# Fewer weight chunks in the attention steps, more in the feed-forward, and one addition put ahead of a merge

## The chip, the cores and the metric

The kernel runs on one core of a Trainium2 chip. The metric is the device time of one execution in microseconds (us). Three executions of the kernel before took 1633.73, 1627.14 and 1630.77 us; the median is 1630.77.

## The reference, cut to what matters

One decoder layer with normalization after each half, for 8 sequences of 256 tokens and 512 features, in float32. The first half is attention with 32 query heads and 8 key/value heads of 128 over a window of 64 tokens. The second half is a gated feed-forward whose three weight matrices are stored as 4-bit codes, with one scale factor for each block of 64 values.

```python
def dequant_nf4(q, absmax, shape):
    w = NF4_CODE[q.reshape(-1)]                 # one of 16 values
    w = w.reshape(-1, BLOCK) * absmax[:, None]
    return w.reshape(shape)

Wg = dequant_nf4(gate_q, gate_absmax, (M, HD))  # M = 1792, HD = 512
Wu = dequant_nf4(up_q, up_absmax, (M, HD))
Wd = dequant_nf4(down_q, down_absmax, (HD, M))
h = silu(x @ Wg.T) * (x @ Wu.T)
ffn = h @ Wd.T

x = layernorm(x + attention(x, wq, wk, wv, wo))
x = layernorm(x + ffn(x))
```

## The kernel before, in words

Every float32 product is made as three matmuls of a high and a low part (`PASSES`), so each operand is split by two engines: ScalarE writes the high part, VectorE or POOL (GpSimd) the low one. All five engines run a list of their own in program order, and semaphores hold them to each other.

**The stages.** First the values v for all tokens (line 640). Then the projection to queries and keys: 40 rounds of seven products each (Strassen-Winograd, line 665), in the text products 0 to 6 of a round. The first 32 of the 280 products stand alone; the others are woven into 57 of the 64 *steps* of the attention. A step n belongs to a key/value head and a sequence. It makes the scores (lines 680, 682), the softmax, the turning of the probabilities (700), the contexts of step n-1 (713) and the output projection of step n-2 (726). Then comes the feed-forward in 28 steps (lines 802 and 821): seven groups of hidden features, each over four blocks of 512 tokens.

**The order by hand.** A woven step has five *places* for a product; `PLACED` says which product stands at which place of which step, four or five of them in a step, 35 in eight steps. In its list every engine calls `after(p)` or `product(p)` at those places. On VectorE, `after(p)` holds the additions (`combine`, written through `add`, line 1088) that make three of the four results of a round from PSUM bank and `s_sb` into `c_sb`: C11 at product 1, C22 at product 5, C12 at product 6. C22 reads bank b, which product 3 filled, and `s_sb`, which ScalarE copies after product 4. Product 6 writes bank b again, so TensorE waits in `product` for C22:

```python
if slot == 6:
    pe.wait_ge(c_added, 3 * r + C22 + 1)
```

**The weight chunks.** The 4-bit weights are widened in 84 chunks of 256 columns. ScalarE packs the codes to bytes (`pack`) and computes eight candidates (`pair_values`, line 917); VectorE takes the bits (`take_bits`, line 1144) and chooses in three predicated copies (`merge`, line 1158); POOL multiplies with the scale factors and splits (`scale`, line 1386); SP stores the chunk (`park`). Chunks below `MID` are made in woven steps, those of `MID_STEPS`, one in each: ScalarE's eight candidates at places 2 and 3, VectorE's merge after place 3 and its bits after place 4, POOL's `scale` in the next step after place 0. `MID` is 35, at the steps n from 2 to 56 with n % 3 != 1, without those about the switch. The other 49 are made in the feed-forward, two or three in each of its first 22 steps (`ffn_chunks`).

**The switch.** Rounds 0 to 19 work on the first half of the tokens, 20 to 39 on the second. In steps 23 and 24, `switch_x` replaces each of the seven factors after the last product that reads it. The new factors are loaded by SP (`load_xs`, line 441) into the buffer that holds a chunk's candidates (`pair_value_mid`), so the first of these loads waits until the last chunk ahead of the switch is scaled.

**In the feed-forward** VectorE's step is: the product of gate and up for column c = 0 (`hid_f`, line 1325), the first chunk, `hid_f` for c = 1, two low parts, the other chunks, then four additions of the results of the step before to `acc` (line 1088). TensorE wants those four banks again two thirds into the next step, for line 821.

Of the kernel before, what the change touches and what calls it, by code (L numbers as in the profile page):

```python
# [60 lines left out]
SLOTS = 7  # L61
BANK_OF = dict(zip(range(SLOTS), "acabaab"))

C11, C22, C12, C21 = range(4)
# [13 lines left out]
STEPS = G * B  # L78
# [10 lines left out]
PLACED = {}  # L89
# [2 lines left out]
    PLACED.update(zip([(n_, i_) for i_ in ((0, 1, 3, 4)[:len(todo_)] if len(todo_) < 5 else PLACES)], todo_))  # L92


def busy(n):

    return (n, 0) in PLACED
# [11 lines left out]

FFN_STEPS = MG * TB  # L110
SWITCH_STEPS = [n_ for n_, i_ in PLACED if SLOTS * SWITCH - 1 <= PLACED[n_, i_] <= SLOTS * (SWITCH + 1)]
MID_STEPS = [n_ for n_ in range(2, STEPS) if busy(n_) and n_ % 3 != 1 and not min(SWITCH_STEPS) <= n_ <= max(SWITCH_STEPS) + 1]
MID_CHUNK = {n_: f_ for f_, n_ in enumerate(MID_STEPS)}
MID = len(MID_STEPS)
LATE_STEPS = 22
# [17 lines left out]
def decoder_layer(nc, x, xT, w_units, w_v, w_o, codes, absmax, masks, identity, out):  # L133
    ctx = ExitStack()
    with ctx:
# [210 lines left out]
        def _(sp):  # L346
# [38 lines left out]
            def load_codes(f):  # L385
                ck = Chunk(f)
                if ck.before("code"):
                    sp.wait_ge(packed, f - ck.before("code") + 1)
                sp.dma_start(ck.buffer("code")[:, :], codes[f]).then_inc(ck.turn(ck.code_sem)[0], 16)
# [9 lines left out]
            def park(f):  # L399
                ck = Chunk(f)  # L400
                sp.wait_ge(w_split_ready, f + 1)
                sp.dma_start(parked[:, :, f * CW:(f + 1) * CW], ck.buffer("split")[:, :, :]).then_inc(ck.turn(ck.parked)[0], 16)

            def mid_chunk(f):
                if f > 0:
                    park(f - 1)
                    load_absmax(f)
# [21 lines left out]
            def load_xs(slot):  # L429
                if slot >= 2:  # L430
                    sp.wait_ge(xc_lo, 2 * SLOTS + slot - 1)
                if slot == 0:

                    sp.wait_ge(w_split_ready, sum(n < min(SWITCH_STEPS) for n in MID_STEPS))
                what = X_SECOND[slot]
# [138 lines left out]
            for n in range(STEPS):  # L574
                gq, b = divmod(n, BPT)
                for place in PLACES:
                    if place == 1:
                        if n in MID_STEPS[:-1]:
                            load_codes(MID_CHUNK[n] + 1)
# [4 lines left out]
                    if place == 2:  # L584
                        if n in MID_STEPS:
                            mid_chunk(MID_CHUNK[n])
                        elif n == MID_STEPS[-1] + 1:
                            park(MID - 1)
# [494 lines left out]
        def _(dve):  # L1083
# [3 lines left out]
            def add(dst, a, b):  # L1087
                return nc.vector.tensor_tensor(dst, a, b, ALU.add)  # L1088
# [18 lines left out]
            def switch_x(slot):  # L1107
                dve.wait_ge(xc_hi, 2 * SLOTS + slot + 1)
                hi, lo = (xc[:, slot, s, :, :].rearrange("p k n -> p (k n)") for s in (HI, LO))
                low(lo, xs[:, slot % 2, :], hi).then_inc(xc_lo, 1)  # L1110

            def split_w(r, slot):
                dve.wait_ge(wc_hi, SLOTS * r + slot + 1)
                low(wc_part(slot, LO), w_factor(r, slot), wc_part(slot, HI)).then_inc(wc_lo, 1)

            def combine(r, quad, kept, copies):

                dve.wait_ge(s_copied, 3 * r + copies)
                if r > 0:
                    dve.wait_ge(c_stored[quad], 16 * r)  # L1120
                add(c_sb[:, quad, :], W_BANK["c" if quad == C11 else "b"], s_sb[:, kept, :]).then_inc(c_added, 1)

            def after(p):

                r, slot = divmod(p, SLOTS)
                if slot == 1:
                    dve.wait_ge(product_done, p + 1)
                    combine(r, C11, 0, 1)
                if slot == 5:
                    combine(r, C22, 0, 3)  # L1130
                if slot == 6:
                    dve.wait_ge(product_done, p + 1)
                    combine(r, C12, 1, 2)
                if r + 1 < R and slot - 1 in BY_DVE:
                    split_w(r + 1, slot - 1)
                if r == SWITCH:
                    switch_x(slot)
# [48 lines left out]
            def split_probs(n):  # L1186
                for bp in range(2):
                    dve.wait_ge(pt_hi, 2 * n + bp + 1)
                    low(pt_parts[:, LO, bp, :], turn_bank(n, bp), pt_parts[:, HI, bp, :]).then_inc(pt_lo, 1)
# [34 lines left out]
            def norm(t):  # L1224
                return nc.vector.tensor_scalar(acc_tile(t), acc_tile(t), mean_var[:, t, 0:1], rstd[:, t:t + 1],
                                               ALU.subtract, ALU.mult)
# [33 lines left out]
            for n in range(STEPS + 2):  # L1260
                def placed(place):
                    if (n, place) in PLACED:
                        after(PLACED[n, place])

                if 0 <= n - 1 < STEPS:
                    split_probs(n - 1)
                if n < STEPS:
                    softmax_max(n, 1)
                    invert_sum(n, 0)
                placed(0)  # L1270
                if 0 <= n - 2:
                    add_y(n - 2, 0)
                placed(1)
                if n < STEPS:
                    invert_sum(n, 1)
                if busy(n):
                    if 0 <= n - 1:
                        split_context(n - 1, range(2))
                    placed(2)
                    softmax_max(n + 1, 0)  # L1280
                    placed(3)
                    if n in MID_STEPS:
                        merge(MID_CHUNK[n])
                    if 0 <= n - 2:
                        add_y(n - 2, 1)
                    placed(4)
                    if n in MID_STEPS and MID_CHUNK[n] + 1 < MID:
                        take_bits(MID_CHUNK[n] + 1)
                else:
                    if n - 1 < STEPS:  # L1290
                        split_context(n - 1, range(1))
                    if n + 1 < STEPS:
                        softmax_max(n + 1, 0)
                    if n == STEPS - 1:
                        dve.wait_ge(acc0_loaded, 32)
                        invert_std(0)
                        for t in range(4):
                            norm(t).then_inc(x1_normed, 1)
                    if n >= STEPS:
                        for t in range(4 * (n - STEPS), 4 * (n - STEPS) + 4):  # L1300
                            split_x1(t)
                    add_y(n - 2, 1)
                    if n - 1 < STEPS:
                        split_context(n - 1, range(1, 2))
                if 0 <= n - 2 and (n - 2) // BPT % G == G - 1:
                    batch_stats(n - 2)
                if n == STEPS:
                    for t in range(4, 8):
                        norm(t).then_inc(x1_normed, 1)
                if n == STEPS - 8:  # L1310
                    variances(0)
# [263 lines left out]
```

## Time and profile before

| | us |
|---|---|
| executions, lowest to highest | 1627.14 to 1633.73 |
| median of three | 1630.77 |
| the profiled execution, its own time | 1625.93 |
| its span, first to last instruction | 1624.1 |
| TensorE busy (share of the span) | 1567.5 (97%) |
| VectorE busy | 1196.3 (74%) |
| ScalarE busy | 1006.5 (62%) |
| POOL busy | 940.6 (58%) |
| granted TensorE clock, mean | 0.995 of full speed |

The span is one execution on the chip. A row of the trace gives start, duration, engine and line of one or several instructions, and in brackets how long the engine stood idle before them and what ended that. PE is TensorE, DVE is VectorE, ACT is ScalarE, SPq is the queue of SP's transfers. The profile puts a wait for several semaphores down to the one that came last.

### The profile page before, as it was taken

To read this page: it belongs to the slowest core of one execution; us is meant where nothing else is said; L and a number is where in the kernel's file an instruction comes from. 1 tells how busy PE (TensorE), PEld (TensorE's weight loads), DVE (VectorE), ACT (ScalarE), POOL (GpSimd) and SP (SyncE) were. 2 spreads that over 40 slices of the span, in tenths; PEclk is the share of its full clock that TensorE was granted. 3 is DMA by queue.
4 is the path that set the end of the run, shared out by engine and by line. 5 is a ranking of instruction groups with operands and counts; after the bars stand their busy time and mean duration, and the time that the engine had idled before them with its cause. 6 is when DMAs were issued, how large, how long until landed. Compare 5 with 4: busy or idle time off the path is not lost.

```text
span 1624.1 us, 25775 instructions
## 1 busy us (share of the span) xinstructions
PE 1567.5 (97%) x7792; PEld 1318.0 (81%) x7792; DVE 1196.3 (74%) x2787; ACT 1006.5 (62%) x2952; POOL 940.6 (58%) x982
## 2 busy tenths in 40 slices
PE   8988999999999999999999999999999999999997
PEld 6877888888888787878888888787888888888886
DVE  5524887888787888777888787787877777776536
ACT  5435777767766777776777767676555555554322
POOL 2347786877776787677877787664033333343212
PEclk9999999999999999999999999999999999999999
DMA  8886555554656555665555555465143341433202
GB/s 296 307 286 213 171 163 168 162 175 144 182 155 202 178 185 153 210 207 179 156 163 171 162 181 156 120 193 168 37 147 123 96 163 57 157 124 104 98 1 104
DMA packets 174170, 260.52 MB, mean 160 GB/s; under 512 B 15568, under 2 KB 132432, under 8 KB 174032
## 3 DMA queue, kind: packets, MB, share of 16 engines
q1 hardware_dynamic: 174032, 258.86, 50.6%
q8 instruction: 64, 1.05, 0.3%
q14 instruction: 74, 0.61, 0.1%
HBM read 169.67 MB, written 89.13 MB: 159 GB/s over the span
## 4 chain that ended last, share of the span: by engine, by line
PE 72%; DVE 12%; ACT 5%; issue 4%; POOL 4%; DMA 3%; SPq 0%; DVEq 0%; ACTq 0%; POOLq 0%
PE ps L802 19%; PE ps L665 17%; PE ps L726 14%; PE ps L821 9%; PE ps L713 4%; DVE pair_value_mid L1158 3%; PE ps L680 3%; PE ps L640 2%; PE ps L700 2%; ACT pair_value_mid L917 2%; PE ps L682 1%; DVE probs L1173 1%; DVE pt_parts L1085 1%; DMA x_raw<-xT 1%; DVE code_bits_mid L1144 1%
## 5 line engine op out<-in xcount | busy, mean ns | idle before, releaser
L665 PE MATMUL ps<-xc,wc 128*128 128x512 f32 x1680 | 437.7, 399 | 30.2 <-DVE c_sb L1088 19.0
L665 PEld LDWEIGHTS ps<-xc,wc 128*128 128x128 f32 x1680 | 305.9, 189 | 96.5 <-issue 33.5
L726 PE MATMUL ps<-wo_parts,o_parts 128*128 128x512 f32 x1536 | 372.8, 391 | 7.3 <-issue 7.2
L726 PEld LDWEIGHTS ps<-wo_parts,o_parts 128*128 128x128 f32 x1536 | 287.2, 188 | 70.9 <-issue 9.8
L802 PE MATMUL ps<-x_parts,ffn_w 128*128 128x512 f32 x1344 | 309.6, 389 | 0.0
L802 PEld LDWEIGHTS ps<-x_parts,ffn_w 128*128 128x128 f32 x1344 | 252.1, 188 | 52.3
L948 ACT ACTIVATE probs<-probs,neg_max 128x128 f32<-128x128 f32 x512 | 198.8, 393 | 100.8 <-DVE neg_max L1178 100.8
L1386 POOL TENSOR_TENSOR wo_parts<-wo_raw,wo_parts 128x512 fp32r<-128x512 f32 x64 | 95.3, 1489 | 162.9 <-ACT wo_parts L832 162.9
L1386 POOL TENSOR_TENSOR q_parts<-qk_raw,q_parts 128x512 fp32r<-128x512 f32 x128 | 177.5, 1392 | 17.7 <-ACT q_parts L832 17.5
L1088 DVE TENSOR_TENSOR acc<-ps,acc 128x512 f32<-128x512 f32 x240 | 157.6, 681 | 40.5 <-PE ps L726 37.3
L1386 POOL TENSOR_TENSOR pair_value_late<-pair_value_late,absmax_sb_late 128x256 f32<-128x256 f32 x49 | 37.4, 763 | 252.7 <-DVE pair_value_late L1158 252.7
L1386 POOL TENSOR_TENSOR probs<-probs,row_inv 128x512 f32<-128x512 f32 x128 | 135.6, 1063 | 51.8 <-DVE row_inv L1184 51.7
L821 PE MATMUL ps<-ffn_w,hid 128*128 128x512 f32 x672 | 156.7, 389 | 0.0
L1158 DVE COPY_PREDICATED pair_value_mid<-code_bits_mid,pair_value_mid 128x1024 f32<-128x1024 uint8 (+2 forms) x105 | 135.5, 1291 | 25.0 <-ACT pair_value_mid L917 22.4
L1052 ACT ACTIVATE silu_g<-ps 128x512 f32<-128x512 f32 x56 | 33.5, 598 | 193.9 <-PE ps L802 193.9
L821 PEld LDWEIGHTS ps<-ffn_w,hid 128*128 128x128 f32 x672 | 126.1, 188 | 26.2
L680 PE MATMUL ps<-k_parts,q_parts 128*128 128x256 f32 x512 | 130.7, 333 | 1.7 <-DVE row_max L1173 1.6
L1158 DVE COPY_PREDICATED pair_value_late<-code_bits_late,pair_value_late 128x1024 f32<-128x1024 uint8 x147 | 129.1, 878 | 3.4
L1085 DVE TENSOR_TENSOR o_parts<-ps,o_parts 128x512 fp32r<-128x512 f32 x128 | 84.4, 688 | 60.3 <-ACT o_parts L832 60.1
L917 ACT ACTIVATE pair_value_late<-code_bits_late 128x256 f32<-128x256 uint8 x392 | 124.9, 403 | 2.5 <-DVE code_bits_late L1144 2.5
L1173 DVE CUSTOM_DVE_ANT_0 probs<-ps,probs 128x128 f32<-128x128 f32 x512 | 118.3, 288 | 4.4
L682 PE MATMUL ps<-k_parts,q_parts 128*128 128x128 f32 x512 | 114.3, 223 | 0.0
(81 smaller groups left out, 2714.1 us busy)
## 6 DMA issues: line engine op xcount, KB each, us to landing
qk_scr<-c_sb SPq DMA_DIRECT2D x160, 256.0 KB, 3.5
qk_raw<-qk_scr SPq DMA_DIRECT2D x64, 640.0 KB, 4.3
v_parts<-v_scr SPq DMA_DIRECT2D x192, 128.0 KB, 2.9
ffn_w<-ffn_parts SPq DMA_DIRECT2D x21, 1024.0 KB, 8.3
w_raw<-w_units SPq DMA_DIRECT2D x40, 512.0 KB, 5.1
v_scr<-v_stage SPq DMA_DIRECT2D x32, 512.0 KB, 5.0
wo_raw<-w_o SPq DMA_DIRECT2D x64, 256.0 KB, 3.8
ffn_parts<-w_split_late SPq DMA_DIRECT2D x49, 256.0 KB, 2.8
```

The source lines that it names most:

```text
L665: mm = nc.tensor.matmul(to, wc[:, slot, s, k, :], xc[:, slot, m, k, :], start=(slot in (0, 1, 3) and k == 0 and n == 0), stop=(k == 1 and ...
L680: nc.tensor.matmul(score[:, j, :, :], q_parts[:, HI, c, j, :], k_parts[n % 2][:, :, ws:ws + P], start=True, stop=False)
L682: mm = nc.tensor.matmul(score[:, j, 0, :], q_parts[:, LO, c, j, :], k_parts[n % 2][:, HI, ws:ws + P], start=False, stop=True)
L726: mm = nc.tensor.matmul(Y, o_half(n, tt)[:, s, h, :], wo_parts[:, (HQ * gq + h) % WO_RING, m, :], start=(h == 0 and k == 0), stop=(h == HQ ...
L802: mm = nc.tensor.matmul(GU[2 * c + kind], w[:, st_, i, col:col + P], xp[tb // 2][:, mv, k, (tb % 2) * 512:(tb % 2) * 512 + 512], start=(k ...
L821: mm = nc.tensor.matmul(DOWN[tt], hid[(s - 1) % 2][:, st_, c, tt * P:(tt + 1) * P], w[:, mv, 4 + c, :], start=(c == 0 and n == 0), stop=(c ...
L917: pair = nc.scalar.activation(ck.buffer("pair")[:, k, :], ck.buffer("bits")[:, 0, :], ACT.Copy, bias=base, scale=slope)
L948: e = nc.scalar.activation(at_, at_, ACT.Exp, bias=neg_max[:, c, j:j + 1], scale=SCALE, accum_out=row_sum[:, c, j:j + 1])
L1088: return nc.vector.tensor_tensor(dst, a, b, ALU.add)
L1158: nc.vector.copy_predicated(view[:, :, 0, :], ck.buffer("bits")[:, level:level + 1, :].broadcast_to([P, 8 >> level, CW]), view[:, :, 1 << ...
L1173: m = nc.vector.tensor_tensor_reduce(out=tile, in0=score[:, j, 0, :], in1=tile, scale=1.0, scalar=-3.4e38, op0=ALU.add, op1=ALU.max, accum ...
L1386: return nc.gpsimd.tensor_tensor(dst, a, b, op)
```

## The change

Two edits. The table of merge steps takes every even step in place of two in three. These are 2 to 22 and 26 to 56, so that `MID` becomes 27 and the feed-forward makes 57 chunks, two or three a step in its first 22 steps: 13 steps of three in place of 5, and four times two such steps in a row. And where product 5 stands at place 4 (steps 6, 14, 22, 30, 38, 46 and 54), VectorE makes C22 after place 3, ahead of the chunk's merge.

```diff
@@ -92,6 +92,10 @@
+EARLY = {p_: p_ // SLOTS for (n_, i_), p_ in PLACED.items() if i_ == 4 and p_ % SLOTS == 5}
@@ -109,7 +113,7 @@
-MID_STEPS = [n_ for n_ in range(2, STEPS) if busy(n_) and n_ % 3 != 1 and not min(SWITCH_STEPS) <= n_ <= max(SWITCH_STEPS) + 1]
+MID_STEPS = [n_ for n_ in range(2, STEPS) if busy(n_) and n_ % 2 == 0 and not min(SWITCH_STEPS) <= n_ <= max(SWITCH_STEPS) + 1]
 MID_CHUNK = {n_: f_ for f_, n_ in enumerate(MID_STEPS)}
 MID = len(MID_STEPS)
@@ -1126,7 +1130,7 @@
-                if slot == 5:
+                if slot == 5 and p not in EARLY:
                     combine(r, C22, 0, 3)
@@ -1279,6 +1283,9 @@
                     placed(3)
+                    if PLACED.get((n, 4)) in EARLY:
+                        combine(EARLY[PLACED[n, 4]], C22, 0, 3)
                     if n in MID_STEPS:
                         merge(MID_CHUNK[n])
```

How the order moves (line numbers behind the edits are higher by 4 to 7 in the changed kernel; a name in brackets is a semaphore that is waited for):

On VectorE, the end of step 6 and the beginning of step 7. Before, C22 (the row with `c_stored1,s_copied`) stands behind the three levels of the merge and an addition to `acc`:

```order
L1178 TENSOR_SCALAR neg_max<-row_max 128x4 [waits max_found]
L1158 COPY_PREDICATED pair_value_mid<-code_bits_mid,pair_value_mid 128x4x256 [waits pairs_ready]
L1158 COPY_PREDICATED pair_value_mid<-code_bits_mid,pair_value_mid 128x2x256 [waits merged]
L1158 COPY_PREDICATED pair_value_mid<-code_bits_mid,pair_value_mid 128x256 [waits merged]
L1088 TENSOR_TENSOR acc<-ps,acc 128x512 [waits acc_loaded0,y_done]
L1088 TENSOR_TENSOR c_sb<-ps,s_sb 128x512 [waits c_stored1,s_copied]
L1144 TENSOR_TENSOR code_bits_mid<-code_u_mid,bit_of 128x256 [waits merged,packed]
L1085 TENSOR_TENSOR pt_parts<-ps,pt_parts 128x512 [waits pt_hi] x2
```

And in the changed kernel:

```order
L1182 TENSOR_SCALAR neg_max<-row_max 128x4 [waits max_found]
L1092 TENSOR_TENSOR c_sb<-ps,s_sb 128x512 [waits c_stored1,s_copied]
L1162 COPY_PREDICATED pair_value_mid<-code_bits_mid,pair_value_mid 128x4x256 [waits pairs_ready]
L1162 COPY_PREDICATED pair_value_mid<-code_bits_mid,pair_value_mid 128x2x256 [waits merged]
L1162 COPY_PREDICATED pair_value_mid<-code_bits_mid,pair_value_mid 128x256 [waits merged]
L1092 TENSOR_TENSOR acc<-ps,acc 128x512 [waits acc_loaded0,y_done]
L1148 TENSOR_TENSOR code_bits_mid<-code_u_mid,bit_of 128x256 [waits merged,packed]
L1089 TENSOR_TENSOR pt_parts<-ps,pt_parts 128x512 [waits pt_hi] x2
```

C22 has moved ahead of the merge; nothing else of this step has.

On POOL, the last `scale` ahead of the switch. Before, it is the first thing but the splits of q in step 22, a whole step ahead of the splits of step 23:

```order
L1386 TENSOR_TENSOR q_parts<-qk_raw,q_parts 128x512 [waits qk_hi] x2
L1386 TENSOR_TENSOR pair_value_mid<-pair_value_mid,absmax_sb_mid 128x256 [waits mid_parked,mid_absmax,merged]
L1386 TENSOR_TENSOR w_split_mid<-pair_value_mid,absmax_sb_mid 128x256
L1386 TENSOR_TENSOR w_split_mid<-pair_value_mid,w_split_mid 128x256 [waits scaled]
L1386 TENSOR_TENSOR probs<-probs,row_inv 128x512 [waits inv_ready]
L1386 TENSOR_TENSOR w_raw<-w_raw,w_tmp 128x256 [waits wc_lo,s_made]
```

And in the changed kernel, in step 23:

```order
L1393 TENSOR_TENSOR k_parts<-qk_raw,k_parts 128x256 [waits qk_hi]
L1393 TENSOR_TENSOR q_parts<-qk_raw,q_parts 128x512 [waits qk_hi]
L1393 TENSOR_TENSOR wc<-w_raw,wc 128x256 [waits wc_hi]
L1393 TENSOR_TENSOR q_parts<-qk_raw,q_parts 128x512 [waits qk_hi]
L1393 TENSOR_TENSOR wc<-w_raw,wc 128x256 [waits wc_hi]
L1393 TENSOR_TENSOR pair_value_mid<-pair_value_mid,absmax_sb_mid 128x256 [waits mid_parked,mid_absmax,merged]
L1393 TENSOR_TENSOR w_split_mid<-pair_value_mid,absmax_sb_mid 128x256
L1393 TENSOR_TENSOR w_split_mid<-pair_value_mid,w_split_mid 128x256 [waits scaled]
L1393 TENSOR_TENSOR probs<-probs,row_inv 128x512 [waits inv_ready]
```

The chunk ahead of the switch is scaled a step later, behind the splits of step 23.

On VectorE in step 5 of the feed-forward (counted from 0), from the second `hid_f` on. Before, one more chunk follows, then the additions:

```order
L1325 TENSOR_TENSOR hid_f<-ps,silu_g 128x512 [waits hid_lo,silu_done]
L1085 TENSOR_TENSOR hid<-hid_f,hid 128x512 [waits hid_hi] x2
L1144 TENSOR_TENSOR code_bits_late<-code_u_late,bit_of 128x256 [waits merged,packed]
L1158 COPY_PREDICATED pair_value_late<-code_bits_late,pair_value_late 128x4x256 [waits pairs_ready]
L1158 COPY_PREDICATED pair_value_late<-code_bits_late,pair_value_late 128x2x256 [waits merged]
L1158 COPY_PREDICATED pair_value_late<-code_bits_late,pair_value_late 128x256 [waits merged]
L1088 TENSOR_TENSOR acc<-ps,acc 128x512 [waits down_done] x4
```

In the changed kernel the four rows from the bits to the last level of the merge stand there twice, at lines 1148 and 1162, and then come the same additions:

```order
L1148 TENSOR_TENSOR code_bits_late<-code_u_late,bit_of 128x256 [waits merged,packed]
L1162 COPY_PREDICATED pair_value_late<-code_bits_late,pair_value_late 128x4x256 [waits pairs_ready]
L1162 COPY_PREDICATED pair_value_late<-code_bits_late,pair_value_late 128x2x256 [waits merged]
L1162 COPY_PREDICATED pair_value_late<-code_bits_late,pair_value_late 128x256 [waits merged]
L1092 TENSOR_TENSOR acc<-ps,acc 128x512 [waits down_done] x4
```

A third chunk has come between the low parts and the additions of this step.

## Rows read from the trace of the kernel before

**Rows 1.** Busy time, share of the span and instructions of each engine.
```profile
PE 1567.5 (97%) x7792; PEld 1318.0 (81%) x7792; DVE 1196.3 (74%) x2787; ACT 1006.5 (62%) x2952; POOL 940.6 (58%) x982
```

**Rows 2.** Waits: engine, line, what for; us in total, times, longest us.
```profile
PE ps L665 <- DVE c_sb L1088: 19.0, 16, 2.8
```

**Rows 3.** Stretches: all, steps 2, 8, 29, 7, 15, 33, 27, 21, 23-24, ..., feed-forward.
```profile
core 0: us, PE busy (x) PEld busy (x) DVE busy (x) ACT busy (x) POOL busy (x), PEclk, DMA share, GB/s
172.50:1050.64 878.14, 853.38 (x4500) 725.50 (x4501) 703.65 (x1866) 640.40 (x1982) 669.02 (x696) 1.00 0.57 171
172.50:189.82 17.32, 16.89 (x87) 14.07 (x88) 12.59 (x35) 14.44 (x45) 12.50 (x14) 1.00 0.64 200
271.64:286.74 15.10, 15.10 (x84) 12.97 (x83) 11.40 (x31) 12.54 (x40) 8.54 (x10) 1.00 0.51 156
608.70:625.14 16.44, 16.44 (x90) 14.09 (x89) 11.30 (x31) 13.40 (x42) 11.33 (x13) 1.00 0.61 185
252.32:271.64 19.32, 16.61 (x90) 14.15 (x89) 14.59 (x38) 11.32 (x35) 16.81 (x18) 1.00 0.56 166
382.34:400.58 18.24, 16.61 (x90) 14.15 (x89) 15.64 (x38) 13.39 (x43) 14.02 (x16) 1.00 0.60 188
676.31:691.39 15.08, 15.08 (x85) 12.97 (x83) 13.89 (x39) 11.99 (x41) 12.77 (x14) 1.00 0.74 229
577.77:593.60 15.83, 15.48 (x85) 12.95 (x82) 13.75 (x36) 12.51 (x42) 11.56 (x12) 1.00 0.46 140
479.17:496.21 17.04, 16.68 (x91) 14.15 (x89) 14.41 (x36) 13.16 (x42) 15.18 (x17) 1.00 0.57 177
511.31:546.23 34.92, 32.23 (x172) 27.06 (x170) 27.17 (x70) 26.24 (x70) 21.06 (x21) 1.00 0.77 243
644.12:648.12 4.00, 4.00 (x11) 3.17 (x12) 3.97 (x9) 0.58 (x3) 3.97 (x5) 0.57 0.78 172
1153.39:1512.43 359.04, 359.04 (x1602) 297.74 (x1601) 270.24 (x388) 192.58 (x538) 124.30 (x141) 1.00 0.35 115
```

**Rows 4.** TensorE in order of time, product 6 in steps 7 and 31.
```profile
256.15 1.62 PE L665 MATMUL ps<-xc,wc 128*128 128x512 f32 x6 [2.71 <-DVE c_sb L1088]
...
644.12 2.85 PE L665 MATMUL ps<-xc,wc 128*128 128x512 f32 x6 [2.76 <-DVE c_sb L1088]
```

**Rows 5.** VectorE in order of time, from the merge of step 6 on.
```profile
250.90 3.92 DVE L1158 COPY_PREDICATED pair_value_mid<-code_bits_mid,pair_value_mid 128x1024 f32<-128x1024 uint8 x3 [0.66 <-ACT pair_value_mid L917]
...
255.32 0.68 DVE L1088 TENSOR_TENSOR c_sb<-ps,s_sb 128x512 f32<-128x512 f32 x1
...
256.83 1.27 DVE L1085 TENSOR_TENSOR pt_parts<-ps,pt_parts 128x512 fp32r<-128x512 f32 x2
```

**Rows 6.** TensorE in order of time, the contexts in step 7.
```profile
261.69 1.56 PE L713 MATMUL ps<-pt_parts,v_parts 128*128 128x512 f32 x9
```

**Rows 7.** POOL (a scale's end, steps 15 and 22) and SP (first load, step 23).
```profile
389.18 0.75 POOL L1386 TENSOR_TENSOR w_split_mid<-pair_value_mid,w_split_mid 128x256 fp32r<-128x256 f32 x1
...
502.10 0.74 POOL L1386 TENSOR_TENSOR w_split_mid<-pair_value_mid,w_split_mid 128x256 fp32r<-128x256 f32 x1
...
516.38 1.04 SPq L441 DMA_DIRECT2D pair_value_mid<-xT  x2
```

**Rows 8.** Feed-forward, a step with three chunks: VectorE, POOL and the chain of waits.
```profile
1232.62 0.42 DVE L1144 TENSOR_TENSOR code_bits_late<-code_u_late,bit_of 128x256 int32<-128x256 int32 x1 [1.52 <-ACT code_u_late L832]
1232.96 2.62 DVE L1158 COPY_PREDICATED pair_value_late<-code_bits_late,pair_value_late 128x1024 f32<-128x1024 uint8 x3
1235.98 0.70 DVE L1144 TENSOR_TENSOR code_bits_late<-code_u_late,bit_of 128x256 int32<-128x256 int32 x1 [0.40 <-ACT code_u_late L832]
1236.60 3.52 DVE L1158 COPY_PREDICATED pair_value_late<-code_bits_late,pair_value_late 128x1024 f32<-128x1024 uint8 x3
1240.01 2.47 DVE L1088 TENSOR_TENSOR acc<-ps,acc 128x512 f32<-128x512 f32 x4
...
1237.35 1.67 POOL L1386 TENSOR_TENSOR w_split_late<-pair_value_late,w_split_late 128x256 fp32r<-128x256 f32 x1
...
1244.00 5.44 PE ps L821 x24
```

## The prediction

> **What bounds the kernel now.** Read the busy times first [rows 1]: TensorE is busy in 97% of the span, VectorE in 74%. Only TensorE can set the end, so the question is where its missing time lies. The waits of TensorE on others name one operand above all: the products of line 665 waited 19.0 us, in 16 pieces of up to 2.8 us, for VectorE's writes of c_sb at line 1088 [rows 2].
>
> Then the busy time by stretches, cut at the first score matmul of each woven step [rows 3]. Steps 2 to 55 take 878.14 us. A step with four products that is held up by nothing takes 15.10 us (step 8), one with five 16.44 us (step 29). Among the 54 steps 33 have four products and 21 five: 33 x 15.10 + 21 x 16.44 = 843.54 us. The excess, **34.60 us**, is all that any change to these steps can win. In the feed-forward the last row shows TensorE busy for 359.04 of 359.04 us over 22 steps of 16.32 us: nothing to win there, and something to lose.
>
> The excess has a pattern. A chunk is merged in two steps of three. The first of the two steps comes after a step without a merge and is clean (steps 8 and 29 are such). Steps after one merge, by their place in the eight-step cycle of products: step 33 (products 1, 2, 3, 4 of a round, counted from 0) 15.08 us, so nothing over; step 27 (3, 4, 5, 6) 15.83, 0.73 over; step 21 (4, 5, 6, 0, 1) 17.04, 0.60 over; step 15 (6, 0, 1, 2, 3) 18.24, 1.80 over, with TensorE idle for 18.24 - 16.61 = 1.63. Steps after two merges are worse, as step 7 with 19.32, 2.88 over [rows 3].
>
> The large stalls are one event. Before product 6 TensorE stands for 2.7 us in steps 7, 31 and 55 (two of the three shown) [rows 4], and for the 1.63 us in step 15 and again in 39. Product 6 overwrites bank b, which VectorE must first have added into the second result, C22. VectorE's timeline shows why the sum is late: the merge runs from 250.90 for 3.92 us, and only at 255.32, behind one more addition, comes the addition to c_sb [rows 5]; product 6 starts at 256.15. C22 needs only the copy made after product 4, so it had been ready ahead of the merge. In step 31 the clock also fell after the gap: granted 0.57 of full speed on average over the next 4 us, so largely 1.2 GHz [rows 3], and six matmuls took 2.85 us in place of 1.62 [rows 4].
>
> **The change, term by term.**
>
> *C22 ahead of the merge* (steps 6, 14, 22, 30, 38, 46, 54, all of them merge steps now). The addition takes 0.68 us, in the time in which VectorE waited 0.66 us for ScalarE's values before the merge [rows 5]; the merge starts as before, and at place 4 one instruction is gone. The wait of product 6 ends before it is reached. Next late would be pt_parts, which the contexts of step 7 need: on VectorE it ended 258.10 - 252.32 = 5.78 us into the step, and contexts start, without the gap, at 261.69 - 252.32 - 2.71 = 6.66 [rows 5, 6]. So 0.9 us is left, and after a single merge more. I take what step 15 has beyond its gap, 18.24 - 16.44 - 1.63 = 0.17 us, for each of steps 7, 15, 31, 39, 47, 55: **1.0 us**. From above it is bounded by the whole gap of 1.63.
>
> *One merge in every second step.* Even steps now follow a step without a merge: clean, as steps 8 and 29. Odd steps all follow one merge, and I give them the rows above: seven steps like 27 (3, 11, ... 51) at 0.73, **5.1 us**; seven like 21 (5, 13, ... 53) at 0.60, **4.2 us**; those like 33, nothing. Bounds: nothing, as VectorE now gets a step without a merge each time; or double.
>
> *The switch of token half, steps 23 and 24.* They take 34.92 us against 31.54, 3.38 over [rows 3], with no merge in step 22. Now step 22 has one, and its chunk is scaled on POOL in step 23 (before, the last chunk was scaled in step 22, by 502.84 [rows 7]). The load of the second half's first factor waits for that, since it overwrites the chunk's values. It was issued at 516.38, 5.07 us into step 23, behind a store on SP [rows 7]. In step 15, at the same place of the cycle, the scale ends 389.93 - 382.34 = 7.59 us into the step [rows 3, 7]; less part of that step's gap, some 7.2. So the load comes 2.2 us later, and I let all of it count: 3.4 + 2.2 = **5.6 us**. Bounds: 3.4, where the store on SP ends last anyway, and twice the delay, 7.8. Behind this wait on SP stand the loads of v and of the next weights, which are wanted a step later or more.
>
> *Step 2* keeps its 0.88 us [rows 3]. Rest: 1.0 + 5.1 + 4.2 + 5.6 + 0.9 = 16.8 us. **Gain in the woven steps: 34.6 - 16.8 = 17.8 us.**
>
> *Eight chunks more in the feed-forward.* 57 in 22 steps in place of 49: 13 steps of three in place of 5, four times two in a row. A chunk costs VectorE 0.42 us of bits and 2.62 of merge when POOL rests, and 0.70 + 3.52 when POOL scales the chunk before it [rows 8]. VectorE is busy for 270.24 of the 359.04 us [rows 3]; eight more at 3.04 to 4.22 make 295 to 304, 82 to 85%. What hides them is that nothing urgent stands behind the merges but the four additions to acc. In a step of three they start at 1240.01, the first is done some 0.7 us later, and TensorE wants its bank at 1244.00 [rows 8]: 3.3 us to spare. In a second step of three in a row VectorE comes in about 1 us later, which leaves about 2.3 us. So this term is **0**. Without that cover each chunk would cost up to its 4.22 us, 34 us for eight, so bounds 0 and 34; I take 0, since five steps of three cost nothing before. Codes, scale factors and stores of the eight chunks move with them on SP, 64 KB to 256 KB each, and the load of a group's weights stays a whole step or more ahead.
>
> For a merge beside POOL's work the rows show 3.52 us against 2.62, and one of POOL's operations 1.67 us in it [rows 8]. The Trainium skill (SBUF — State Buffer, "SBUF: two separate sides") says that a VectorE operation with two inputs in SBUF and a GpSimd operation lock a shared pair of ports, and that whoever comes second waits for the whole instruction. By that rule a thicker feed-forward makes every merge a slow one; it speaks against the change, and is the fourth rival below.
>
> **Sum.** The profiled execution took 1625.93 us (span 1624.1), 0.3% under the median of the runs, 1630.77. 1625.93 - 17.8 = 1608.1, a ratio of 0.989; on the median this makes **1613 us**.
>
> **The rivals.**
>
> 1. *The odd steps come out clean too* (12%). For it: each comes after one merge and a recovered step, with less load of its own. Against: steps 27 and 21 had also just one merge before them. The excess left would be 0.9 + 3.4: gain 30.3, time 1600.
>
> 2. *The stall changes its name* (12%): product 6 no longer waits for C22, but the contexts behind it wait for pt_parts, as VectorE's merge is as long as before. For it: only 0.9 us to spare in step 7. Price: the 1.63 us of step 15 stays in six steps, 9.8 us; gain 8.0, time 1623.
>
> 3. *The switch loses more* (10%): the late load meets ScalarE's queue in order, and six factors follow in two buffers. With 8 us in place of 2.2, the gain is 12, time 1619.
>
> 4. *VectorE becomes the bound of the feed-forward* (8%). If every chunk costs 4.22 us, the 49 old ones add at most 49 x 1.18 = 58 us and eight new ones 34: 270 + 58 + 34 = 362 us in 359. It decides once VectorE's work and its waits for ScalarE's packed codes (1.52 us before a bits row [rows 8]) exceed 16.32 us a step. With one such wait in each of 22 steps, 362 + 33 = 395, so 36 us more: **1649 us, slower** (4%). If only the second steps of three fall behind, 2.5 us in each of four, the gain shrinks to 8: 1623 (4%). Against it: TensorE never waited there, and most merges of the second chunk met an idle POOL.
>
> That the change does not do what it says is excluded: the order shows 27 and 57 chunks, and C22 ahead of the merge.
>
> **How the numbers follow.** Forecast 58%, rivals as above. About 0.5%, 8 us, is what a measurement of this kernel can tell from no change. Faster by more: the forecast, rivals 1 and 3, and part of rival 2, 58 + 12 + 10 + 5 = 85%. Within: the rest of rival 2 and the small form of rival 4, 11%. Slower: 4%. The range takes in the forecast's bounds (odd steps nearly clean, 1603; doubled residues, 1622) and rival 3: 1602 to 1622.
>
> **What would show it.** In the profile after: line 665's waits for c_sb fall from 19 us to about 5, with no gap over 1.6 us before product 6; odd steps at 15.8 and 17.0, even ones at 15.1 and 16.4; the load at the switch some 7 us into step 23; lines 802 and 821 still without idle time; VectorE busier late, idler early. A feed-forward longer than 16.32 us a step, or step 7 still near 18 us, would prove it wrong.

## The result, and the profile after

The changed kernel takes 1621.87 us (median of five, 1619.56 to 1623.91), the kernel before, timed beside it, 1628.12 us: a ratio of **0.9954 [0.9931, 0.9976]**, or 6.2 us less. The forecast was 17.8 us less. The profiled execution took 1623.91 us, its span is 1622.0 us. In the changed kernel the lines of before stand four to seven lower: 665 is 669, 802 and 821 are 806 and 825, 1088 is 1092.

Busy times, from the page of the changed kernel, answering to [rows 1]:

```profile
PE 1570.7 (97%) x7792; PEld 1320.5 (81%) x7792; DVE 1191.9 (73%) x2787; ACT 1008.0 (62%) x2952; POOL 941.6 (58%) x982
```

They hardly moved, and show neither the gain nor where the rest of it went. The waits do (engine, line, what for; us in total, times, longest), answering to [rows 2]:

```profile
PE ps L669 <- DVE c_sb L1092: 8.9, 15, 0.9
PE ps L825 <- DVE acc L1092: 4.2, 2, 3.5
ACT code_u_late L836 <- DMA code_sb_late<-codes: 16.3, 4, 5.2
```

TensorE's wait for `c_sb` fell from 19.0 us to 8.9, not to the 5 of the forecast, and no piece is over 0.9. The second row is new: in the feed-forward TensorE never waited before, and now it waits for VectorE's additions. The third row leads to its root, as shown below: ScalarE waits for codes.

The stretches, answering to [rows 3]: all of steps 2 to 55, then steps 3, 5, 7, 8, then 23 and 24, and the feed-forward to the end of the span:

```profile
core 0: us, PE busy (x) PEld busy (x) DVE busy (x) ACT busy (x) POOL busy (x), PEclk, DMA share, GB/s
174.78:1039.85 865.07, 852.07 (x4500) 726.02 (x4501) 669.03 (x1834) 618.59 (x1910) 644.35 (x672) 1.00 0.56 169
192.24:208.80 16.56, 15.53 (x85) 12.95 (x82) 13.37 (x36) 9.85 (x33) 14.01 (x15) 1.00 0.37 111
223.88:240.99 17.11, 16.73 (x91) 14.13 (x88) 13.23 (x36) 10.41 (x33) 15.20 (x17) 1.00 0.50 155
256.06:272.53 16.47, 16.47 (x91) 14.10 (x89) 12.74 (x37) 10.22 (x34) 15.78 (x17) 1.00 0.61 177
272.53:287.60 15.07, 15.07 (x84) 12.95 (x82) 11.38 (x31) 12.53 (x40) 8.52 (x10) 1.00 0.51 158
509.83:547.39 37.56, 34.84 (x172) 29.31 (x170) 30.20 (x73) 25.94 (x70) 25.94 (x25) 0.91 0.70 217
1144.41:1622.00 477.59, 463.12 (x2049) 382.37 (x2047) 358.93 (x527) 239.04 (x645) 169.41 (x177) 0.99 0.33 112
```

The woven steps went from 878.14 to 865.07 us: 13.1 won. The feed-forward and what follows took 1624.1 - 1153.39 = 470.7 us before and takes 477.6 now: 6.9 lost. 13.1 - 6.9 = 6.2 us, as much as the medians differ by. (The two spans differ by 2.1 us only: in the profiled execution after, the stretches ahead of step 2 and between the woven steps and the feed-forward were 4.1 us longer, two places that the change does not touch.)

**Where the woven gain fell short.** Step 7 is clean (16.47), as are 15, 31, 39, 47 and 55, and the even steps but 2 and 24. Step 5 has 0.67 over, near the 0.60 of the forecast. But step 3 and its six likes (11, 19, ... 51) have 16.56 - 15.10 = 1.46 over, where I had 0.73. VectorE, GpSimd and TensorE in order of time in step 19, which is one of them:

```profile
458.70 0.91 DVE L1182 TENSOR_SCALAR neg_max<-row_max 128x4 f32<-128x4 f32 x1
459.53 0.68 DVE L1092 TENSOR_TENSOR c_sb<-ps,s_sb 128x512 f32<-128x512 f32 x1
...
458.30 1.29 POOL L1393 TENSOR_TENSOR wo_parts<-wo_raw,wo_parts 128x512 fp32r<-128x512 f32 x1 [1.75 <-ACT wo_parts L836]
...
460.36 1.63 PE L669 MATMUL ps<-xc,wc 128*128 128x512 f32 x6 [0.88 <-DVE c_sb L1092]
```

An instruction on 128x4 numbers that takes 0.17 us elsewhere takes 0.91 here and ends at 459.61, 0.02 us behind GpSimd's split (459.59). The sum of C22 stands right behind it. In a step without a merge ScalarE has no candidates to compute and comes to the output weights sooner: 11.5 us into step 19 of before, which has no merge, against 13.7 in its steps 3 and 27, which have one. GpSimd's split follows and falls on neg_max: 0.90 us in that step 19, 0.17 in 3 and 27. My model, step 27 of before, was itself a merge step.

**Where the 6.9 us of the feed-forward went.** From SP's queue to TensorE, in order of time:

```profile
1249.91 1.90 SPq L520 DMA_DIRECT2D ffn_w<-ffn_parts  x3
1251.86 1.54 SPq L393 DMA_DIRECT2D code_sb_late<-codes  x1
...
1263.81 0.42 ACT L836 ACTIVATE code_u_late<-code_sb_late 128x256 uint8<-128x256 uint8 x1 [5.23 <-DMA code_sb_late<-codes]
...
1264.25 0.43 DVE L1148 TENSOR_TENSOR code_bits_late<-code_u_late,bit_of 128x256 int32<-128x256 int32 x1 [6.86 <-ACT code_u_late L836]
...
1268.24 3.44 DVE L1162 COPY_PREDICATED pair_value_late<-code_bits_late,pair_value_late 128x1024 f32<-128x1024 uint8 x3
1271.57 2.48 DVE L1092 TENSOR_TENSOR acc<-ps,acc 128x512 f32<-128x512 f32 x4
...
1272.40 7.29 PE L825 MATMUL ps<-ffn_w,hid 128*128 128x512 f32 x24 [3.51 <-DVE acc L1092]
```

and the same load in the chain of waits, with its time from issue to landing:

```profile
1251.86 11.93 DMA code_sb_late<-codes
```

Read upwards: TensorE stands 3.51 us for acc; the additions are late behind two merges; the merges behind bits for which VectorE was idle 6.86 us; the bits behind a pack for which ScalarE was idle 5.23; the pack behind a load of 128 KB that took 11.93 us, where the median of its kind is 2.9. That load was issued right behind three of 1 MB, the next group's weights. The same happens at 1186.69 (11.56 us) and costs TensorE 0.69. After the gap of 3.51 us the granted clock fell to 0.77, and the row of 24 matmuls took 7.29 us, against 5.60 for the same row in steps without a gap. 0.69 + 3.51 + 1.69 = 5.9 of the 6.9. Measured by the starts of these rows, TensorE loses 1.2 us about the first place, 5.4 about the second and 0.2 later.

### The profile page after: what moved, and what is told of

Its sections match the earlier page's. It is cut to its first block, busy times and chain, and to the rows that moved or that the text cites. A ratio compares the mean times of both kernels' runs of the same rounds, so it can differ in the third digit from the quotient of the medians.

```text
span 1622.0 us, 25768 instructions
## 1 busy us (share of the span) xinstructions
PE 1570.7 (97%) x7792; PEld 1320.5 (81%) x7792; DVE 1191.9 (73%) x2787; ACT 1008.0 (62%) x2952; POOL 941.6 (58%) x982
## 4 chain that ended last, share of the span: by engine, by line
PE 71%; DVE 14%; ACT 4%; DMA 4%; issue 4%; POOL 2%; SPq 1%; DVEq 0%; ACTq 0%; POOLq 0%
PE ps L669 19%; PE ps L730 15%; PE ps L806 14%; PE ps L825 7%; PE ps L717 4%; PE ps L684 4%; PE ps L644 4%; DVE pair_value_mid L1162 3%; PE ps L704 2%; DVE pair_value_late L1162 2%; PE ps L686 1%; DMA code_sb_late<-codes 1%; DVE probs L1177 1%; DVE pt_parts L1089 1%; DVE acc L1092 1%
## 5 line engine op out<-in xcount | busy, mean ns | idle before, releaser
L1393 POOL TENSOR_TENSOR q_parts<-qk_raw,q_parts 128x512 fp32r<-128x512 f32 x128 | 173.8, 1364 | 25.2 <-ACT q_parts L836 25.1
L1393 POOL TENSOR_TENSOR pair_value_late<-pair_value_late,absmax_sb_late 128x256 f32<-128x256 f32 x57 | 42.1, 738 | 235.6 <-DVE pair_value_late L1162 235.6
L1162 DVE COPY_PREDICATED pair_value_late<-code_bits_late,pair_value_late 128x1024 f32<-128x1024 uint8 x171 | 157.4, 920 | 4.0
L921 ACT ACTIVATE pair_value_late<-code_bits_late 128x256 f32<-128x256 uint8 x456 | 145.6, 403 | 21.5 <-POOL w_split_late L1393 15.0
L1092 DVE TENSOR_TENSOR c_sb<-ps,s_sb 128x512 f32<-128x512 f32 x120 | 81.9, 682 | 50.7 <-PE ps L669 41.2
L1162 DVE COPY_PREDICATED pair_value_mid<-code_bits_mid,pair_value_mid 128x1024 f32<-128x1024 uint8 (+2 forms) x81 | 105.0, 1297 | 18.0 <-ACT pair_value_mid L921 16.2
```

The lines of the kernel that those rows point to most:

```text
L921: pair = nc.scalar.activation(ck.buffer("pair")[:, k, :], ck.buffer("bits")[:, 0, :], ACT.Copy, bias=base, scale=slope)
L1162: nc.vector.copy_predicated(view[:, :, 0, :], ck.buffer("bits")[:, level:level + 1, :].broadcast_to([P, 8 >> level, CW]), view[:, :, 1 << ...
L1393: return nc.gpsimd.tensor_tensor(dst, a, b, op)
```

## The experiments

Ten kernels, with 4 to 12 executions each. They ran in three groups on three chips, each group with the kernel before beside it, and the ratios are to that: 1630.86 us for the first four (thin only to GpSimd waits), 1629.72 for sum moved, thirds, all three and the last, 1628.06 for weights between and the one with 35 woven. So medians of different groups compare to 2 or 3 us only; the last two columns, in us from each one's profile, say more.

| run | us, median | ratio to before | steps 2 to 55 | feed-forward |
|---|---|---|---|---|
| before | 1628.12 | 1 | 878.1 | 470.7 |
| changed | 1621.87 | 0.9954 [0.9931, 0.9976] | 865.1 | 477.6 |
| thin only | 1634.11 | 1.0025 [1.0009, 1.0040] | 877.5 | 477.2 |
| early only | 1615.89 | 0.9914 [0.9890, 0.9938] | 868.3 | 470.7 |
| codes ahead | 1613.44 | 0.9906 [0.9883, 0.9930] | 865.5 | 470.8 |
| GpSimd waits | 1613.94 | 0.9904 [0.9879, 0.9928] | 859.6 | 476.0 |
| sum moved | 1609.99 | 0.9872 [0.9850, 0.9894] | 852.5 | 476.0 |
| thirds | 1694.04 | 1.0392 [1.0367, 1.0417] | 863.7 | 550 |
| weights between | 1615.51 | 0.9915 [0.9897, 0.9932] | 864.6 | 470.7 |
| all three | 1604.17 | 0.9842 [0.9817, 0.9868] | 853.1 | 470.7 |
| all three, 35 woven | 1612.52 | 0.9897 [0.9880, 0.9915] | 860.8 | 470.8 |
| **all three, no merge in 22** | **1601.81** | **0.9825 [0.9799, 0.9851]** | 850.0 | 470.7 |

### One part of the change at a time

```diff
-EARLY = {p_: p_ // SLOTS for (n_, i_), p_ in PLACED.items() if i_ == 4 and p_ % SLOTS == 5}
+EARLY = {}
```

> The merges thinned to every second step, 27 chunks, but C22's sum back behind the merge. My theory: product 6 in steps 7, 15, 31, 39, 47, 55 again waits for C22 behind one merge, as in step 15 of the kernel before (18.24 us against the 16.47 of the changed kernel): 6 x 1.77 = 10.6 us more than the changed kernel, so about 1632.5 us, slower than before by some 4 us; the feed-forward as long as in the changed kernel (477.6 us). Rival: with single merges the place of C22 is worth only the 0.17 us that steps 7 and so on had over in the forecast; then 1623 us.

```diff
-MID_STEPS = [n_ for n_ in range(2, STEPS) if busy(n_) and n_ % 2 == 0 and not min(SWITCH_STEPS) <= n_ <= max(SWITCH_STEPS) + 1]
+MID_STEPS = [n_ for n_ in range(2, STEPS) if busy(n_) and n_ % 3 != 1 and not min(SWITCH_STEPS) <= n_ <= max(SWITCH_STEPS) + 1]
```

> C22's sum ahead of the merge, but the merges in two steps of three as before (35 chunks woven, 49 in the feed-forward). My theory: the gaps of before ahead of product 6 (2.71, 1.63, 2.76, 1.63, 2.73 us in steps 7, 15, 31, 39, 55, and some 3 us of low clock behind two of them) go, up to 0.9 us left in steps 7, 31, 55; gain 11 to 14 us, and the feed-forward keeps its 470.7 us: 1614 to 1618 us, so better than the whole change. Rival: after two merges the stall only moves to the contexts (pt_parts), steps 7, 31, 55 stay near 19 us: 1624 us.

Both came out by my theory. Thinning alone leaves steps 7, 15, 31, 39 and 47 at 18.24 to 18.26 us (55 at 19.87) and still pays for the feed-forward: 1634.11 us, slower than before by 0.25%. The earlier sum alone wins 9.8 us in the woven steps, loses nothing in the feed-forward, and at 1615.89 us **beats the whole change**. So thinning, as the change does it, buys 868.3 - 865.1 = 3.2 us and costs 6.9.

With two merges ahead, steps 7, 31 and 55 keep the 0.9 us of the theory (17.4 us). What waits there is not the contexts, as the forecast and the rival had it, but the output projection. VectorE and TensorE in step 7 of the run with the earlier sum alone:

```profile
255.82 0.68 DVE L1092 TENSOR_TENSOR acc<-ps,acc 128x512 f32<-128x512 f32 x1
257.24 1.27 DVE L1089 TENSOR_TENSOR pt_parts<-ps,pt_parts 128x512 fp32r<-128x512 f32 x2
...
256.60 3.00 PE L730 MATMUL ps<-wo_parts,o_parts 128*128 128x512 f32 x12 [0.66 <-issue]
...
260.80 1.44 PE L717 MATMUL ps<-pt_parts,v_parts 128*128 128x512 f32 x8
```

The profile names no releaser for the 0.66 us. In the kernel `project_out` waits there for the addition to acc behind the merge (`y_added`), which ends at 256.50, 0.10 us before the projection starts. pt_parts ends at 258.51, 2.3 us ahead of the contexts. In the changed kernel, with one merge, the addition ends at 258.05 and the projection starts at 258.46: 0.4 us to spare.

### The codes behind the weights

```diff
-            late = expansion("_late", st, 2, 2, 2, 3, 3)
+            late = expansion("_late", st, 2, 3, 2, 3, 3)
...
+                if f + 3 < CHUNKS:
+                    load_codes(f + 3)
                 if f + 2 < CHUNKS:
-                    load_codes(f + 2)
                     load_absmax(f + 2)
...
+            load_codes(MID + 2)
```

> The changed kernel with three buffers for the late chunks' codes, each load issued one chunk earlier. Theory (the codes' load stands behind the 3 MB of a group's weights and lands 11.6 to 11.9 us after its issue): with a chunk more in hand ScalarE no longer waits for it, line 825 no longer waits for acc, the feed-forward falls from 477.6 to about 470.7 us, the time by 6.9 to some 1615 us. Rival (two steps of three chunks in a row are too much for VectorE whatever the load does): the waits for acc (0.69 and 3.51 us) and the 477.6 us stay, 1622 us.

The feed-forward in this run's stretches:

```profile
1140.49:1611.30 470.81, 460.53 (x2049) 381.44 (x2047) 359.24 (x527) 238.88 (x645) 168.60 (x177) 0.99 0.34 113
```

Back to 470.8 us (the median fell by 8.4 us, for 6.9 expected), with the same steps of three chunks in a row and VectorE as busy as in the changed kernel (359.24 against 358.93): VectorE was not overloaded, it was kept waiting. The slowest load of codes still took 11.8 us, but ScalarE's waits for codes fell from 16.3 us to 1.3, and its waits for GpSimd behind them, 15.0 us in the changed kernel, to 3.6. But a third buffer also moves loads to other times, so I went for the bytes themselves, with two buffers:

```diff
+                if tb in (2, 3) and mg + 1 < MG:
+                    load_ffn(mg + 1, [tb - 1])
                 if tb == 1 and mg + 1 < MG:
...
-                    load_ffn(mg + 1)
+                    load_ffn(mg + 1, [0])
```

> The changed kernel with a group's 3 MB of weights issued as 1 MB in each of three steps, in place of three at once; codes in two buffers as before. Theory (codes land late because 3 MB stand ahead of them): delay falls to about 3 us behind 1 MB, so codes land some 6 us after their issue, the waits of line 825 for acc go, feed-forward 471 us, about 1615 us. Rival (not the bytes ahead, but the third buffer itself gave the gain of the run with three code buffers, by taking codes ahead of steps that are short of time anyway): waits stay, 1621 us.

Neither was right: 1694 us, with 67.0 us of waits for weights at line 806 (808 in this kernel). SP and TensorE in order of time at the first of five:

```profile
1209.70 0.61 SPq L520 DMA_DIRECT2D ffn_w<-ffn_parts  x1
...
1218.06 7.18 PE L808 MATMUL ps<-x_parts,ffn_w 128*128 128x512 f32 x20 [16.10 <-DMA ffn_w<-ffn_parts]
```

TensorE was ready at 1201.96; the last third was issued at 1209.70. On SP it stood behind the stores and loads of its step's chunks, which wait for GpSimd until the step is over. ScalarE never waited for codes here, but with such stalls in TensorE everything else has time, so the run settles nothing about them. It shows only that SP's place in its list may lag the step by half a step. Then with the thirds put between the chunks of one step:

```diff
+                rest = [1, 2] if tb == 2 and mg + 1 < MG else []
                 for f in ffn_chunks(s):
                     late_chunk(f)
+                    if rest:
+                        load_ffn(mg + 1, [rest.pop(0)])
+                for part in rest:
+                    load_ffn(mg + 1, [part])
...
-                    load_ffn(mg + 1)
+                    load_ffn(mg + 1, [0])
```

> The changed kernel, codes in two buffers, with the 3 MB of a group's weights issued 1 MB at a time: the first where all three stood, the others behind the first and the second chunk's issues of the next step (two chunks earlier than the last third in the run with thirds over three steps, where that third was issued some 6 us after TensorE wanted it). Theory (what made the codes late is the bytes ahead of them): each load of codes has at most 1 MB ahead, ScalarE does not wait for codes, no wait for acc at line 825 nor for weights at line 806, feed-forward 471 us, 1615 us. Rival 1 (only a third buffer helps): waits for acc stay, 1621 us. Rival 2 (the last third still comes late): waits for weights at line 806, over 1625 us.

The waits for codes, their time from issue to landing, and the feed-forward of this run:

```profile
ACT code_u_late L841 <- DMA code_sb_late<-codes: 2.4, 2, 1.3
...
DMA to landing us min/median/max: 2.0/3.0/8.2
...
1142.67:1613.40 470.73, 460.53 (x2049) 381.44 (x2047) 358.87 (x527) 238.74 (x645) 168.29 (x177) 0.99 0.35 113
```

1615.51 us and 470.7 in the feed-forward, with the slowest load of codes at 8.2 us in place of 11.9: the order on one queue alone takes the loss away. The cause is shown from two sides.

### The sum behind neg_max

```diff
+                if n % 8 == 3 and busy(n):
+                    pool.wait_ge(neg_max_ready, 2 * (n + 1) + 1)
                 if n in WO_STEPS:
                     split_wo(*WO_STEPS[n])
```

> The changed kernel with GpSimd waiting, in the busy steps 3, 11, ... 51, for VectorE's neg_max of the next step before its split of the output weights. Theory (neg_max takes 0.91 us in place of 0.17 because it meets GpSimd's 1.29 us split): neg_max 0.17 us there, these steps fall from 16.56 to about 15.8 us, 7 x 0.74 = 5.2 us less, 1617 us. Rival (the sum of C22 is late in these steps for another reason, and neg_max's length is only in the shade of it): steps stay at 16.56 us, 1622 us.

VectorE and GpSimd in order of time in step 19 of this run, and the step's stretch:

```profile
455.15 0.17 DVE L1182 TENSOR_SCALAR neg_max<-row_max 128x4 f32<-128x4 f32 x1
455.23 0.69 DVE L1092 TENSOR_TENSOR c_sb<-ps,s_sb 128x512 f32<-128x512 f32 x1
...
455.40 1.29 POOL L1393 TENSOR_TENSOR wo_parts<-wo_raw,wo_parts 128x512 fp32r<-128x512 f32 x1 [2.40 <-DVE neg_max L1182]
```

```profile
442.50:458.32 15.82, 15.53 (x84) 12.95 (x83) 12.72 (x36) 9.86 (x33) 13.01 (x14) 1.00 0.39 117
```

The theory holds: neg_max 0.17, the steps 15.82. The seven are worth 5.2 us; the woven steps won 5.4. The median fell by 7.9 us, more than that; the profile gives 1.6 us more in the feed-forward, which still has its waits, and I leave the rest open. Another way to the same wait is to put the sum ahead of what makes it late, here in steps 5, 13, ... and 3, 11, ...:

```diff
+MOVED = {p_: p_ // SLOTS for (n_, i_), p_ in PLACED.items()
+         if p_ % SLOTS == 5 and (i_ == 1 and n_ % 8 == 5 or i_ == 3 and n_ % 8 == 3)}
...
-                if slot == 5 and p not in EARLY:
+                if slot == 5 and p not in EARLY and p not in MOVED:
...
                 placed(0)
+                if PLACED.get((n, 1)) in MOVED:
+                    combine(MOVED[PLACED[n, 1]], C22, 0, 3)
                 if 0 <= n - 2:
                     add_y(n - 2, 0)
...
                     placed(2)
+                    if PLACED.get((n, 3)) in MOVED:
+                        combine(MOVED[PLACED[n, 3]], C22, 0, 3)
                     softmax_max(n + 1, 0)
```

> The changed kernel with C22's sum one work item earlier also in the two other kinds of odd step: in steps 5, 13, ... 53 ahead of the first addition to acc, in steps 3, 11, ... 51 ahead of the next step's row maxima. Theory (what is left over in odd steps is the wait of product 6 for C22, whatever makes VectorE late): steps 5, 13, ... fall from 17.08 to about 16.5 us, steps 3, 11, ... from 16.56 to about 15.6, though neg_max still takes 0.9 us there; 7 x 0.6 + 7 x 1.0 = 11 us, so about 1611 us. Rival (the row maxima or acc, now 0.7 us later, become the wait): half of it or less, 1617 us or more.

Steps 3 and 5 of this run:

```profile
188.76:204.18 15.42, 15.24 (x84) 13.03 (x83) 12.77 (x36) 9.86 (x33) 13.28 (x14) 1.00 0.39 120
219.28:235.70 16.42, 16.42 (x90) 14.08 (x89) 13.19 (x36) 10.40 (x33) 15.16 (x17) 1.00 0.52 162
```

Step 5 is clean, step 3 has 0.3 over, and the woven steps fall by 12.6 us. In step 19 neg_max now takes 0.33 us: it comes later, meets only the end of the split, and ends with it again (452.59 and 452.56).

### Together, and the rest of the forecast

The run with all three has the edits of codes ahead, GpSimd waits and sum moved.

> Three code buffers, GpSimd's wait for neg_max, and C22's sum earlier in all odd steps that reach product 6, together. If the three losses are separate: 6.9 from the feed-forward, 7 x 1.3 from steps 3, 11, ..., 7 x 0.6 from steps 5, 13, ...: 20 us under the changed kernel, 1602 us. If C22's earlier place makes GpSimd's wait worthless: 1604 us. If VectorE is merely late elsewhere: 1609 us.

1604.17 us. Beside the sum moved alone only the feed-forward is shorter (470.7 for 476.0); the woven steps are the same (853.1 for 852.5). So GpSimd's wait is worth nothing once the sum is early, the second of the three guesses. Then back to 35 woven chunks (the one edit on MID_STEPS, as above):

> As the run with all three parts, but merges in two steps of three again (35 chunks woven, 49 in the feed-forward). It asks what the thinning is worth once C22 is early, codes come ahead and GpSimd waits. If my reading is right, steps after two merges keep a late pt_parts: 7, 31, 55 at 17.4 (0.9 over), 13 and 37 some 1.2 over, 10 and 34 some 0.5 to 4.5 over, 49 at 15.9: together 7 to 10 us more than with 27 chunks, and the feed-forward no shorter: 1611 to 1614 us. Rival (thinning is worth nothing once C22 is early): 1604 us as with 27 chunks.

8.35 us more in the medians, 7.7 in the woven steps: with the three other edits in, thinning is worth that and costs the feed-forward nothing. It lies in the steps after two merges, but not at pt_parts, as I had expected. Steps 7, 31 and 55 (17.4) make 2.7 us of it, 13 and 37 (17.7 and 17.6) 2.4, and step 34 (19.6 for 16.4) alone 3.2, where product 6 stands 2.73 us for C22. Against these, steps 23 and 24 take 3.2 us less, having no merge in step 22. Last, the switch:

```diff
-MID_STEPS = [n_ for n_ in range(2, STEPS) if busy(n_) and n_ % 2 == 0 and not min(SWITCH_STEPS) <= n_ <= max(SWITCH_STEPS) + 1]
+MID_STEPS = [n_ for n_ in range(2, STEPS) if busy(n_) and n_ % 2 == 0 and n_ != 22 and not min(SWITCH_STEPS) <= n_ <= max(SWITCH_STEPS) + 1]
```

> As the run with all three, and no merge in step 22 (26 chunks woven, 58 in the feed-forward). Theory of the forecast (the merge in step 22 delays the load at the switch): steps 23 and 24 fall from 37.6 to about 35 us, 2 to 2.6 us less than all three: 1600 us. Rival (the switch costs what it costs, as in the run with C22 alone moved, which has no merge in step 22 and 36.4 us in steps 23 and 24): at most 1 us less, or a chunk more in the feed-forward takes it back.

Steps 23 and 24 in the run with all three, and in this one:

```profile
503.91:541.86 37.95, 32.61 (x171) 26.91 (x170) 30.35 (x73) 26.08 (x70) 26.07 (x25) 1.00 0.67 215
```

```profile
504.12:538.89 34.77, 32.37 (x172) 26.98 (x170) 27.25 (x70) 26.31 (x71) 20.86 (x21) 1.00 0.76 236
```

3.2 us less in these steps, 2.4 in the medians, whose intervals overlap. The load of the first factor was issued 5.06 us into step 23 here and 7.61 in the run with all three, as in the changed kernel, there 0.02 us behind the end of GpSimd's scale. So the merge in step 22 costs what the theory says. The load is not all that counts there, though: in the run with C22 alone moved it was issued at 5.06 us too, and the two steps took 36.4. What held them up there stays open. This kernel has the lowest median of the study, 1601.81 us.

## Why the prediction fell short, by its own steps

- **"C22 ahead of the merge": right in the gain, not in what is next late.** Steps 7, 15, 31, 39, 47, 55 have 0.03 us over where I left 0.17, 0.8 us better in six steps. Thinning alone shows that the gap comes back without it. The stall did not pass to pt_parts (rival 2). The forecast took pt_parts for what is next late; it is the addition to acc, for which the output projection waits after two merges (0.9 us in steps 7, 31 and 55), and which has 0.4 us to spare after one.
- **"One merge in every second step": half right.** Even steps are clean, steps like 33 too, steps like 21 have some 0.64 over for 0.60. The seven like 27 were mis-sized: 1.46 in place of 0.73, 5.1 us. The row I took had the right products but a merge of its own, and so another meeting of VectorE and GpSimd. In before, steps 19 and 43 have those products, no merge in them, and 16.5 us; they were the better model. This term stayed within its bound, "or double".
- **"The switch": right in its size and its cause**, 6.0 us over (5.6 forecast): the load came 2.5 us later (2.2 forecast), and without the merge in step 22 the time comes back. It did not come as more idle time in this execution: TensorE was idle for 2.7 us in steps 23 and 24 before and after, and the matmuls took 2.6 us longer, at a granted clock of 0.91. In the run with all three, at full clock, it is idle time, 5.3 us.
- So the woven gain was 17.8 - 5.1 + 0.8 - 0.4 = 13.1 us.
- **"Eight chunks more in the feed-forward: 0": wrong**, 6.9 us. VectorE's busy time was forecast well, 294.65 us in the first 359.04 for 295 to 304. The step that failed is the sentence that the codes "move with them on SP" and that the weights' load "stays a whole step or more ahead". I asked whether the weights come in time, and not what stands behind them on the queue. With three chunks in 13 of 22 steps, two buffers of codes do not reach over the 12 us in which 3 MB go by. Rival 4's small form had the size (10 us) and the place, but as a load on VectorE; the runs with codes ahead and with weights between show VectorE as busy and the loss gone. The profile of before had a hint: ScalarE waited 8.5 us for codes in the feed-forward, three times, up to 4.6, at no cost to TensorE yet.
- That 1621.87 us still falls inside the forecast's range, at its edge, is luck: the range was made of doubled residues and the switch, and held no loss in the feed-forward.

## What to carry to other kernels

Before moving work into a stretch with slack, list for each queue what is issued behind its largest transfer, and count how many units of work its buffers bridge: the slack of the engine does not help if its input stands behind megabytes. Take the price of a step from one with the same work on *all* engines, not on the engine in question only. And run the parts of a change apart: here one part alone beat the whole, and the other part lost time until a third thing was mended.

## What the runs showed of the hardware

An operation of 128x4 numbers on VectorE took 0.91 us in place of 0.17 beside one of GpSimd's, ending 0.02 us after it; with GpSimd held back it took 0.17. The Trainium skill (SBUF — State Buffer, "Who interferes with whom") says that a VectorE instruction of this kind can take the port pair shared with GpSimd for its whole length, and then one waits for the other's end; the trace agrees, 459.61 against 459.59.

A load of 128 KB issued behind 3 MB on one queue landed after 11.93 us, against a median of 2.9; in these 11.93 us the core's DMA engines were busy for 0.93 of the time and moved 341 GB/s in all. The Trainium skill (DMA: Bandwidth & Descriptors, "Queues, rings and completion order") says that each engine takes what one queue gave it in order; the run with the weights issued 1 MB at a time between the chunks agrees, with 8.2 us for its slowest load of codes.

A gap of 3.51 us of TensorE was followed by a granted clock of 0.77 of full speed over 7.29 us, so partly 1.2 in place of 2.4 GHz, and 1.69 us more for 24 matmuls. The length of the gap alone does not tell what follows: behind 2.70 us in the run with thinning only, the same 24 took 7.32 us, and behind 2.84 us in the run in which GpSimd waits, 5.70.
